# Grouped attention laid out with keys on partitions: maximum over key tiles in PSUM, spread back and subtracted

### What does this kernel compute?

```python
q = layernorm(x, ln_q_g, ln_q_b) @ Wq * 64 ** -0.5        # 16 heads of 64
k, v = jnp.split(media @ Wkv, 2, axis=-1)                 # media: the 1601 context rows
sim = jnp.einsum('bhid,bhjd->bhij', q, k)
sim = jnp.where(media_mask[:, None, None, :], sim, neg_inf)
attn = jax.nn.softmax(sim, axis=-1)
out = jnp.einsum('bhij,bhjd->bhid', attn, v)
x = x + jnp.tanh(attn_gate) * (out @ Wo)
```

### What was edited?

The stage is written anew with keys on partitions. A score tile is 128 keys by 512 columns (both heads of the slot, all 256 queries), made by three 512-column matmuls into one of four PSUM banks; a slot has 13 such tiles, and no transposes of probabilities. ScalarE copies each tile out with the mask as a bias per partition (`take_scores`). VectorE keeps a running maximum over the 13 tiles in the PSUM bank `ps_x`, tile by tile, and writes the last one to SBUF as `high`. TensorE transposes `high`, VectorE takes the maximum over what were the partitions (`highest`), and TensorE spreads the result over all partitions into the same bank (`spread_tops`). VectorE subtracts it from the stored scores in three groups of 6, 4 and 3 tiles (`shift`), and ScalarE takes the exponential of each group in place. GpSimd adds the 13 tiles of probabilities up (`add_up`), and a small matmul with ones gives the sums (`take_sums`). The two heads' g share one PSUM bank; the first head's g is made between transposing and spreading the maxima, the second's behind it, and its low half stands on VectorE between the first and the second subtraction. The values have a PSUM bank of their own (`ps_v`), filled and taken by ScalarE alone; three pieces of each batch stand among the scores of its first slot, the others behind the scores.

The core of the diff (declarations, waits of unchanged form and unchanged helpers left out):

```diff
-            def scores(s):
-                i, qt = s // 2, s % 2
...
+            def scores(j, k):
+                keys = slice(k * P, (k + 1) * P)
+                out = ps_s[(KT * j + k) % 4][:, :]
+                pe.matmul(out, ctx_hi[:, keys], g_hi[:, :], start=True, stop=False)
+                pe.matmul(out, ctx_hi[:, keys], g_lo[:, :], start=False, stop=False)
+                pe.matmul(out, ctx_lo[:, keys], g_hi[:, :], start=False, stop=True).then_inc(scored, 1)
...
+            def turn_tops(J):
+                pe.wait_ge(maxed, KT * (J + 1))
+                for t in range(4):
+                    ins = pe.transpose(ps_x[:, t * P:(t + 1) * P], high[:, t * P:(t + 1) * P], st.ident[:, :])
+                ins.then_inc(turned, 1)
+
+            def spread_tops(J):
+                pe.wait_ge(tops_ready, J + 1)
+                for t in range(4):
+                    ins = pe.matmul(ps_x[:, t * P:(t + 1) * P], tops[:, t:t + 1].to_broadcast([P, P]), ident_r[:, :],
+                                    start=True, stop=True)
+                ins.then_inc(m_ready, 1)
+
+            def take_sums(J, j):
+                pe.wait_ge(added_up, ADDS * (J + 1))
+                for t in range(4):
+                    ins = pe.matmul(ps_m[:, 2 * t:2 * t + 2], sums[j % 2][:, 0, t * P:(t + 1) * P], ones[:, :], start=True, stop=True)
+                ins.then_inc(sums_made, 1)
...
+            def slot(b, j, first, last):
...
+                pe.wait_ge(g_ready, J + 1)
+                if j == 0:
+                    pe.wait_ge(ctx_ready, b + 1)
+                for k in range(KT):
+                    if k % 2 == 0 and (started or k > 2):
+                        pe.wait_ge(taken, KT * J + (k - 2 if k < KT - 1 else k - 3))
+                    scores(j, k)
+                    if k == 3 and finishing:
+                        spread_inverse(J - 2)
+                    if k == 7 and finishing:
+                        output(J - 2, (j - 2) % NJ)
+                    if k in FILLS_IN_LOOP.get(j, {}):
+                        make_v(b, FILLS_IN_LOOP[j][k])
...
+                    pv((j - 1) % NJ, 0)
+                if fills:
+                    make_v(b, fills.pop(0))
+                turn_tops(J)
...
+                    make_g(b + (j + 1) // NJ, J + 1, (j + 1) % NJ, [0])
+                spread_tops(J)
+                if not ending:
+                    make_g(b + (j + 1) // NJ, J + 1, (j + 1) % NJ, [1])
...
+                    pv((j - 1) % NJ, 1)
...
+                    take_sums(J - 1, (j - 1) % NJ)
...
+            def running_max(J, j, k):
+                tile = probs[j % 2][:, k, :]
+                dve.wait_ge(taken, KT * J + k + 1)
+                dve.sem_inc(dve_passed, 1)
+                if k == 0:
+                    dve.tensor_copy(ps_x[:, :], tile).then_inc(maxed, 1)
+                else:
+                    dve.wait_ge(maxed, KT * J + k)
+                    dve.tensor_tensor(high[:, :] if k == KT - 1 else ps_x[:, :], tile, ps_x[:, :], ALU.max).then_inc(maxed, 1)
...
+            def shift(J, j, n):
...
+                dve.tensor_tensor(s, s, ps_x[:, :].unsqueeze(1).to_broadcast([P, count, W]), ALU.subtract).then_inc(shifted, 1)
...
+                for k in range(KT):
+                    running_max(J, j, k)
+                    if finishing and k == 4:
+                        normalise(J - 2)
+                    if finishing and k == 9:
+                        add(J - 2, b if j >= 2 else b - 1)
...
+                highest(J)
+                shift(J, j, 0)
+                if not ending:
+                    g_low(J + 1)
+                shift(J, j, 1)
+                if j == NJ - 1 and not last:
+                    context_low(b + 1)
+                    place_bias(b + 1)
+                shift(J, j, 2)
...
+            def take_scores(b, J, j, k):
+                act.wait_ge(scored, KT * J + k + 1)
+                act.activation(probs[j % 2][:, k, :], ps_s[(KT * j + k) % 4][:, :], ACT.Identity,
+                               bias=bias_now[:, k:k + 1]).then_inc(taken, 1)
...
+            def add_up(J, j, first):
...
+                pool.tensor_tensor(both, p[:, 0:0 + 2, :], p[:, 2:2 + 2, :], ALU.add).then_inc(added_up, 1)
+                for n, k in enumerate(range(4, 12, 2)):
...
+                    pool.tensor_tensor(both, both, p[:, k:k + 2, :], ALU.add).then_inc(added_up, 1)
...
+                pool.tensor_tensor(one, one, other, ALU.add).then_inc(added_up, 1)
...
+                pool.tensor_tensor(one, one, p[:, KT - 1, :], ALU.add).then_inc(added_up, 1)
```

More of the change, by code:

```diff
@@ L681, in grouped_attention_phase @@
[L681 to L682 removed]
+    GROUPS = [range(0, 6), range(6, 10), range(10, KT)]
+    PV_RUNS = [range(0, 6), range(6, KT)]
+    assert HG == 2 and NJ == 8 and V_PARTS == 7 and (NJ * KT) % 4 == 0
+    FILLS_IN_LOOP = {0: {6: (0, 0), 8: (0, 1), 11: (0, 2)}}
+    FILLS_BEHIND = [[(0, 3), (0, 4), (0, 5), (0, 6)]] + [[(1 + j // 2, f) for f in ((3, 4, 5, 6) if j % 2 else (0, 1, 2))]
+                                                        for j in range(NJ - 2)] + [[]]
@@ L858, in pv @@
+                    ins = pe.matmul(out, ctx_lo[:, c], wv_hi[i % 2][:, :], start=False, stop=True)
+                ins.then_inc(v_made, 1)
+            def pv(j, run):
                 v = v_sb[j // 2 % 2]
-                for k in PV_TILES[part]:
+                for k in PV_RUNS[run]:
                     w = min(P, S - k * P)
@@ L960, in _ @@
+            pe.wait_ge(consts_ready, 2)
+            make_g(0, 0, 0, [0, 1])
+            drive(pe, slot)
+            J = J_ALL
+            spread_inverse(J - 2)
             output(J - 2, NJ - 2)
-            for part in range(len(PV_TILES)):
-                wait_turned(rnd, part, 0, "over")
-                pv(NJ - 1, part)
+            pe.wait_ge(exped, NG * J)
+            for run in range(2):
+                pv(NJ - 1, run)
             pe.wait_ge(x_added, J - 1)
+            take_sums(J - 1, NJ - 1)
@@ L1133, in _ @@
             context_high(0)
-            g_high(0, 0)
-            drive(act, batch)
-            for g, s in ((3, 0), (0, 0), (2, 0), (3, 1)):
-                take_probs(J_ALL // 2, g, 0, s, "over")
+            g_high(0)
+            drive(act, slot)
+            copy_inverse(J_ALL - 2)
             copy_inverse(J_ALL - 1)
```

571 lines of the change are left out of this document (242 added, 329 removed).

### Where does the old version spend its time?

One profiled execution on the slowest core, in us unless ns is written; L12 is line 12 of the kernel. 1 busy time (PEld: TensorE's weight loads), 2 busy tenths in 40 slices (PEclk: granted clock), 3 DMA queues, 4 the chain that ended last, 5 costly groups with the idle time before them and its releaser, 6 DMA issues. The chain is left out here.

```text
span 5928.7 us, 105399 instructions
## 1 busy us (share of the span) xinstructions
PE 5422.6 (91%) x37144; PEld 4315.0 (73%) x37144; DVE 2898.4 (49%) x4864; ACT 2744.9 (46%) x5391; POOL 826.1 (14%) x1101
## 2 busy tenths in 40 slices
PE   7999999999998799698988869858999999999997
PEld 6888888888886577455555559547888888888886
DVE  3444444444444343566566646234444444444444
ACT  4554554554553355345455520335554454554552
POOL 1111111111101122111111032001111111111101
PEclk9999999999998899789899979878999999999998
DMA  1000000000000000222222100210000000000000
GB/s 50 8 1 8 8 1 8 8 1 8 1 1 15 24 0 0 45 39 36 37 42 37 27 31 0 81 38 15 8 1 9 8 1 9 8 1 8 1 1 29
DMA packets 36812, 97.40 MB, mean 16 GB/s; under 512 B 12576, under 2 KB 24096, under 8 KB 35232
## 3 DMA queue, kind: packets, MB, share of 16 engines
q1 hardware_dynamic: 36384, 91.71, 6.9%
HBM read 59.04 MB, written 2.10 MB: 10 GB/s over the span
## 5 line engine op out<-in xcount | busy, mean ns | idle before, releaser
L976 DVE CUSTOM_DVE_ANT_0 L_attn_probs<-L_attn_ps_s,L_attn_bias 128x1608 f32<-128x1608 f32 x512 | 938.5, 1833 | 945.7 <-PE L_attn_ps_t L839 936.5
L1076 ACT ACTIVATE L_attn_pT<-L_attn_ps_t 128x512 f32<-128x512 f32 (+1 forms) x1536 | 746.1, 486 | 1240.2 <-PE L_attn_ps_t L839 1240.2
L839 PE MATMUL L_attn_ps_t<-ident,L_attn_probs 128*128 128x128 f32 (+1 forms) x6656 | 1010.6, 278 | 18.5 <-DVE L_attn_v_sb L988 7.3
L839 PEld LDWEIGHTS L_attn_ps_t<-ident,L_attn_probs 128*128 128x128 f32 (+1 forms) x6656 | 753.0, 140 | 217.7 <-issue 136.2
L1099 ACT ACTIVATE L_attn_probs<-L_attn_probs,L_attn_negmax 128x1601 f32<-128x1601 f32 x512 | 832.0, 1625 | 2.9 <-DVE L_attn_negmax L976 2.8
L863 PE MATMUL L_attn_ps_u<-L_attn_pT,L_attn_v_sb 128*64 128x256 f32 (+1 forms) x6656 | 830.5, 387 | 0.0
L1626 ACT ACTIVATE L_cross_probsT<-L_cross_ps_st 128x512 f32<-128x512 f32 (+1 forms) x832 | 482.9, 597 | 471.2 <-PE L_cross_ps_st L1352 452.5
L863 PEld LDWEIGHTS L_attn_ps_u<-L_attn_pT,L_attn_v_sb 128*64 128x64 f32 (+1 forms) x6656 | 433.1, 136 | 244.3 <-issue 45.8
L1512 DVE TENSOR_REDUCE L_cross_part<-L_cross_ps_s 128x1 f32<-128x804 f32 x512 | 500.9, 993 | 185.8 <-PE L_cross_ps_s L1339 183.1
L822 PE MATMUL L_attn_ps_s<-L_attn_ctx_hi,L_attn_g_hi 128*128 128x402 f32 x2048 | 511.6, 372 | 38.8 <-issue 32.3
L822 PE MATMUL L_attn_ps_s<-L_attn_ctx_lo,L_attn_g_hi 128*128 128x402 f32 x2048 | 468.7, 351 | 0.0
(11 more groups left out here) (275 smaller groups left out, 8378.9 us busy)
## 6 DMA issues: line engine op xcount, KB each, us to landing
L_cross_kx<-A SPq DMA_DIRECT2D x256, 100.5 KB, 2.8
L_attn_ctx_in<-in_ctxT SPq DMA_DIRECT2D x16, 804.0 KB, 4.4
memory_ctx<-in_ctx SPq DMA_DIRECT2D x8, 832.0 KB, 5.9
Bw<-in_ctxT SPq DMA_DIRECT2D x8, 804.0 KB, 4.4
memory_ctxT<-in_ctxT SPq DMA_DIRECT2D x8, 804.0 KB, 4.4
A<-in_L_mlp_w SPq DMA_DIRECT2D x4, 1024.0 KB, 5.9
...
```

The source lines that it names most:

```text
L839: ins = pe.transpose(ps_t[g % 2][0:w, (k % 4) * P:(k % 4 + 1) * P], source[:, k * P:k * P + w], st.ident[:, :])
L976: dve.tensor_tensor_reduce(out=by_chunk(probs[qt]), in0=by_bank(ps_s), in1=by_chunk(bias), scale=-1.0, scalar=BIG, op0=ALU.add, op1=ALU.mi ...
L1076: act.activation(pT[j % 2][s // 2][0:w, tiles[0]:tiles[-1] + 1, s % 2 * P:(s % 2 + 1) * P], ps_t[g % 2][0:w, 0:P * len(tiles)].rearrange(" ...
```

### How fast was the old version?

| | |
|---|---|
| three runs | 5920.94, 5926.13 (median), 5966.59 us |
| profiled execution | 5930.45 us; its span 5928.7 us |
| TensorE (PE) busy | 5422.6 us, 91% of the span |
| weight loads (PEld) busy | 4315.0 us, 73% |
| VectorE busy | 2898.4 us, 49% |
| ScalarE busy | 2744.9 us, 46% |
| GpSimd busy | 826.1 us, 14% |
| mean granted TensorE clock | 0.953 of full speed |

### Did it help?

Change in run time: -2.3%.

The changed kernel takes 0.9766 of the time before, with a 95% interval of 0.9733 to 0.9799: faster. Its profiled execution took 5778.07 us against 5930.45, 152 less, where 142 less (5790) was forecast. One of its four executions was disturbed (16067 us) and is left out; the others are 5778.07, 5778.59 and 5833.08.

The account below looks back on a forecast made before the run. TensorE's issue bounds the kernel; afterwards a ring of engines does. Batch 8 x 25.65 + 4.2 = 209.4 against 219.0; 9.6 times 8 less 6 is 71 per phase, 142 for two: 5930 - 142, about 5790 us; range 5690 to 6020.

Parts of the forecast that it names:

- The ring's route: Slot: exponentials, takes, fifth score tile, normalise, output, then next spread of maxima; 25.65 us per slot, chance 0.45.
- the walk: Step-by-step timing of one slot between spreads of maxima, with 0.05 us per hop between engines; 25.65 us.
- The hop into TensorE: Delay from another engine's end to TensorE's start, read from normalise's end to output's start; 0.15 us.
- Rival D: Slot: everything at its lower bound, ScalarE's instructions overlapping by 0.1; 24.85 us a slot, about 5690 us, chance 0.09.
- TensorE's own work: Slot: TensorE's need falls from 26.96 to about 22.7 us; work through the first four score tiles ends at 8.6.
- Normalise and output: Slot: output waits some 0.8 us for normalise, which stands behind VectorE's fifth maximum.
- The unknown price: VectorE's maximum reading and writing one PSUM bank: 0.69 us plus 0.04 for waiting on itself.
- Rival C: VectorE's maximum in PSUM costs 1.22 us, making VectorE the ring; 30.3 a slot, about 6390 us, chance 0.09.
- Rival A: Slot: small latencies, 0.15 per dependent maximum and three hops, use up the gain; 26.45 us, 5890 total, chance 0.20.
- Rival B: TensorE's clock falls to half in the slot's new waits; slot 27.15 to 27.7, time 5980 to 6050 us, chance 0.17.
- Batch ends: Batch edge: context's low half 1.7, ScalarE's loop turn 1.5, lower clock 1; together 4.2 us per batch.
- Phases and whole: Both grouped phases: 9.6 us gained per batch, 6 lost at each phase's end; 71 per phase, 142 together.

Follow-up runs that it names:

- e1: Changed kernel with ScalarE's third exponential of a slot moved behind the next slot's takes; ratio 0.9447 to the kernel before, median 5613.24 us.
- e2: Changed kernel with normalise on VectorE behind the fourth maximum instead of the fifth; ratio 0.9594 to the kernel before, median 5705.98 us.
- e4: Changed kernel with a 1.5 us ScalarE copy added ahead of the third exponential; ratio 1.0236 to the kernel before, median 6087.04 us.
- e7: Changed kernel with ScalarE's batch loop turning ahead of the last slot's first exponential; ratio 0.9687 to the kernel before, median 5756.81 us.

### Why the prediction came out right, step by step

- **The ring's route: right.** Exponentials, takes, fifth tile, then normalise and output: both waits stood where they were put, with the releasers named, and e1, e2 and e4 moved the slot by moving those steps.
- **VectorE: right within 0.3.** The first subtraction ended 3.35 after its start (3.36 said), the third 7.81 after it (8.10 by the walk); each next instruction starts 0.08 ahead of the end of the one before.
- **ScalarE: 0.2 to 0.4 too long.** The last exponential ended at 922.08 (918.80 + 3.28), 9.65 behind the spread (912.43, which is the first subtraction's start less the walk's hop of 0.05), not 9.83, and the takes follow one another every 0.57 ((2.40 - 0.69)/3), not 0.69. The hop into TensorE was read as 0.15 and is 0.04 here (923.24 to 923.28). Together the fifth tile starts 10.85 behind the spread and not 11.36, which is nearly all of why the slot is 25.13 and not 25.65, and most of why TensorE waited 1.44 to 1.61 and not 2.1. Rival D's overlap of ScalarE's instructions was thus real.
- **TensorE's own work: right, but for the sums.** From the spread to the end of the fourth score tile it took 8.75 (912.43 to 921.18), 8.6 was said. The four sums in it took 0.81 (917.41 to 918.22) where at most 0.41 was put; all of it was hidden, as was said.
- **Normalise and output: right in place, the wait read short.** 0.8 was said and 0.45 is printed; by starts 0.61 was lost, and 0.72 with the output's slower start.
- **The unknown price: right.** A maximum within PSUM took 693 ns in the mean of 1408, and four in a row 2.88, so 0.73 each. The reason given for it was none, though: a slope read from two lengths (512 and 1608) can't fail to fit both, so what was left was a guess, and it held. Rival C would have needed 0.96.
- **Rival A: not seen.** The second take ends at 923.24 (921.98 + 0.57 + 0.69) and the tile that waits for it starts at 923.28; four maxima in a row, each waiting for the one before, lose 0.04 each.
- **Rival B: not in the slots, but near.** Clock 1.00 with two waits a slot. The prediction read the Trainium skill ("TensorE: Matmul & The Clock Gate", psum-queue depth-cycling) as making every slot pay; this trace doesn't bear that out, with matmul groups that cycle through four banks with idles between at a clock of 1.00, while e4's slots do swing between the two levels. The walk's wait of 2.1 was closer to that side than the measured one.
- **Batch ends: the step that failed, 4.2 said and 6.8 measured** (207.8 less 8 slots of 25.13). Missing in the sum: that the low half of the context holds the next batch's first score tile (3.18 of idle, then half clock), and the 2.34 of the bias copy, which the sum doesn't name. ScalarE's turn was put at 1.5; e7 gave 34 us for ten edges, 3.4 each: in the mean 1.9 of ScalarE's idle (12.0 over five edges of the first phase, 7.3 over five of the second), and TensorE at half clock once more behind its wait (3.05 at the edge shown). The slots, 0.52 shorter, made up for it 8 times over a batch, 201.0 + 6.8 against 205.2 + 4.2: two errors of opposite sign, so that the batch fits by luck as well.
- **Phases and whole: 142 said, 175.6 gained in the phases, 152 in the profile.** The batches gave 11.2 each and not 9.6, the phase's end cost some 2 and not 6 (8 times 11.2 less the 87.8 that a phase gained in the mean), and the middle took 23 back at a lower clock, which no step of mine had a term for. That the whole lies within 10 us is thus partly luck; the phases were 34 off.
